# Second cross-attention by four quarters of TensorE's array instead of one block matrix per batch row

## Chip, cores and metric

One core of one Trainium2 chip. The metric is the device time of the whole program in microseconds, as the median of a few runs. Smaller is better.

## The reference, cut to what matters

Two layers, each a gated cross-attention over a short context and a mixture of experts. Tokens: 4 batch rows of 512, 128 wide. Context: 77 keys for each batch row. The second cross-attention has 16 heads of 8 channels, masks keys beyond a valid length (69 of 77 here), and sends its result through a 128 x 128 output matrix:

```
x = x + tanh(g_xattn[0]) * xattn0(layernorm(x), ctx)         # 8 heads of 64
x = x + tanh(g_ffn[0])   * experts0(layernorm(x))            # 8 experts, the best one
x = x + tanh(g_xattn[1]) * xattn1(layernorm(x), ctx, valid)  # 16 heads of 8
x = x + tanh(g_ffn[1])   * experts1(layernorm(x))            # 8 experts, the best two

# xattn1
q, k, v = x @ Wq[h], ctx @ Wk[h], ctx @ Wv[h]                # per head h
scores  = where(key > valid, -1e6, q @ k.T / sqrt(8))
out     = concat_h(softmax(scores) @ v) @ Wo
```

## The kernel before

Everything is fp32, except the mask rows and the routing, which are bf16. The 2048 tokens are 16 tiles of 128 rows. One program for each engine is written out by hand, in one order, with semaphores; the stages follow each other as: products of the context with the weights (`pe_products`), first attention, first routing, first experts, second attention, second routing, second experts, sum and store.

Both attentions are one function for each engine (`pe_attention` L648, `act_attention` L534, `dve_attention` L458, `pool_attention` L622). They are software pipelines over steps `t`: in step `t` an engine does stage `k` for tile `t - k`, with the stages of L436: statistics of the row, its reciprocal root (ScalarE, logarithm and exponential), normalised row (GpSimd), scores, softmax, sums, values, residual, the same three for the second norm, router product, logits. Each engine's order in a step is the order of the code, so an instruction that waits holds back all behind it on its engine.

To work on the full array, heads are folded into a block matrix per batch row. For the second attention `score_mat1` holds `Wq_h k_h` for all 16 heads, so a tile's scores are one product of its normalised row (`xn_t`) with 128 x 1232 columns, in three PSUM banks of 308, 462 and 462 columns (L689 to L703); a mask row (`drop`, one contracted row, L698) is added ahead of each. VectorE takes the maximum and subtracts it, bank by bank (L473, L481), ScalarE takes the exponential (L598), VectorE sums it (L500) and takes the reciprocal, GpSimd multiplies (L619). TensorE turns the probabilities in ten chunks of 128 rows and less (L663, groups of four, four and two, in banks 4 and 5; the third group waits until ScalarE has copied the first out of bank 4, L659), ScalarE copies them (L570), and ten products with `value_mat1`, into which the output matrix is folded, give the attention's output (L722). VectorE adds it to the residual (L492) and takes the statistics of rows (L516 to L532).

The block matrices are made in `24` parts (`pe_part` L395, `act_part` L416): VectorE builds the value blocks at the start (L378 to L379), GpSimd the key blocks in the first steps of the first attention (L646); TensorE multiplies a part, ScalarE copies it. Nine parts lie in the steps of the first attention (L591, L728), seven in the first routing (L853 to L871, L885 to L915), five behind the first experts (L1346 to L1349), and three in the first steps of the second attention, whose scores wait for all 24 (L688).

The first routing finds the rows of each expert slot: `at_row` by VectorE and ScalarE (L809 to L868), sixteen row products by TensorE (L910), read by VectorE (L815); then GpSimd gathers rows (L933).

## Time and profile before

| | us |
|---|---|
| median of three runs | 465.54 |
| the three runs | 464.72, 465.54, 468.51 |
| span of the profiled execution, first to last instruction | 467.1 |
| TensorE busy | 383.1 (82%) |
| VectorE busy | 292.0 (63%) |
| GpSimd busy | 248.6 (53%) |
| ScalarE busy | 198.7 (43%) |

The profile is of one execution; its own time is not listed apart from its span. Its times are us from the first instruction. Stages in it: first attention from about 32 to 97, first routing to 114, first experts to 182, second attention to 326, second routing to 345, second experts to 445. A busy share is an average over stages with different limits, so the stretches are read one by one. In the rows PE is TensorE, PEld its weight load, DVE VectorE, ACT ScalarE, POOL GpSimd; an fp32 product is two passes, so two instructions.

### The profile page before, as it was taken

To read this page: it belongs to the slowest core of one execution; us is meant where nothing else is said; L and a number is where in the kernel's file an instruction comes from. 1 tells how busy PE (TensorE), PEld (TensorE's weight loads), DVE (VectorE), ACT (ScalarE), POOL (GpSimd) and SP (SyncE) were. 2 spreads that over 40 slices of the span, in tenths; PEclk is the share of its full clock that TensorE was granted. 3 is DMA by queue.
4 is the path that set the end of the run, shared out by engine and by line. 5 is a ranking of instruction groups with operands and counts; after the bars stand their busy time and mean duration, and the time that the engine had idled before them with its cause. 6 is when DMAs were issued, how large, how long until landed. Compare 5 with 4: busy or idle time off the path is not lost.

```text
span 467.1 us, 8347 instructions
## 1 busy us (share of the span) xinstructions
PE 383.1 (82%) x2534; PEld 306.0 (66%) x2535; DVE 292.0 (63%) x780; ACT 198.7 (43%) x544; POOL 248.6 (53%) x227
## 2 busy tenths in 40 slices
PE   2879999977999999779999999986159988888800
PEld 1557888754999996226667676675049978777700
DVE  1668889855555552385877877774856654545524
ACT  3456777645223332332454464453504423232322
POOL 0398868603677754232446455350247777777722
PEclk9989999976999999795999999999558999999955
DMA  7890000000111110940000000000001111111153
GB/s 224 319 316 10 12 19 18 25 23 11 43 50 46 45 39 31 318 131 1 0 13 8 12 13 6 13 12 24 0 23 47 52 51 51 55 46 51 51 166 124
DMA packets 19347, 29.17 MB, mean 62 GB/s; under 512 B 4349, under 2 KB 11313, under 8 KB 19185
## 3 DMA queue, kind: packets, MB, share of 16 engines
q1 hardware_dynamic: 14625, 19.56, 12.9%
q0 software_dynamic: 3968, 8.13, 5.3%
q10 hardware_dynamic: 720, 1.05, 0.6%
q8 instruction: 18, 0.29, 0.3%
q14 instruction: 16, 0.13, 0.1%
HBM read 21.52 MB, written 7.21 MB: 61 GB/s over the span
## 4 chain that ended last, share of the span: by engine, by line
PE 51%; POOL 22%; issue 12%; DVE 5%; DMA 5%; ACT 3%; SPq 0%; ACTq 0%; POOLq 0%; DVEq 0%
PE ps L989 12%; PE ps L701 9%; PE ps L722 8%; PE ps L999 6%; POOL y_scratch L940 6%; POOL xg L933 6%; PE ps L663 4%; POOL work L619 4%; POOL xn L632 3%; PE ps L698 3%; POOL xo L614 2%; DMA xg<-xn_scratch,ids_get 2%; PE ps L327 1%; DVE base L1407 1%; PE ps L405 1%
## 5 line engine op out<-in xcount | busy, mean ns | idle before, releaser
L989 PE MATMUL ps<-xg_t,score_mat 128*128 128x128 f32 x680 | 89.9, 282 | 0.5 <-DVE score_mat L1045 0.2
L619 POOL TENSOR_TENSOR work<-work,rec 128x616 f32<-128x616 f32 (+1 forms) x30 | 52.0, 1734 | 65.5 <-DVE rec L506 65.5
L989 PEld LDWEIGHTS ps<-xg_t,score_mat 128*128 128x128 f32 x680 | 82.7, 195 | 2.1 <-issue 1.3
L940 POOL DMA_INDIRECT y_scratch<-y_out,ids_put x62 | 64.2, 1035 | 29.0 <-DVE y_out L1068 16.0
L933 POOL DMA_INDIRECT xg<-xn_scratch,ids_get x62 | 61.7, 995 | 30.0 <-issue 17.1
L701 PE MATMUL ps<-score_mat,xn_t 128*128 128x462 f32 (+1 forms) x160 | 70.2, 538 | 1.8 <-ACT xn_t L553 1.7
L999 PE MATMUL ps<-w_down,work 128*128 x496 | 65.2, 275 | 0.1
L722 PE MATMUL ps<-value_mat,probs_t 128*128 128x128 f32 (+1 forms) x480 | 61.4, 281 | 1.1 <-ACT probs_t L570 1.1
L999 PEld LDWEIGHTS ps<-w_down,work 128*128 128x128 f32 x496 | 60.2, 192 | 0.3 <-issue 0.3
L722 PEld LDWEIGHTS ps<-value_mat,probs_t 128*128 128x128 f32 (+1 forms) x480 | 57.2, 194 | 2.0 <-ACT probs_t L570 1.4
L570 ACT COPY probs_t<-ps 128x512 f32<-128x512 f32 (+1 forms) x96 | 36.2, 430 | 52.0 <-PE ps L663 51.4
L481 DVE TENSOR_TENSOR work<-ps,mx 128x308 f32<-128x308 f32 (+1 forms) x80 | 39.0, 537 | 25.3 <-ACT work L598 24.8
L1014 ACT COPY xg_t<-ps 128x128 f32<-128x128 f32 x62 | 16.5, 266 | 76.1 <-PE ps L979 76.1
L473 DVE TENSOR_REDUCE mx<-ps 128x4 f32<-128x308 f32 (+1 forms) x80 | 39.2, 527 | 10.2 <-PE ps L701 9.8
L1045 DVE COPY score_mat<-shared 128x512 f32 (+1 forms) x62 | 33.3, 539 | 18.4 <-issue 10.7
L1060 DVE TENSOR_TENSOR work<-ps,b_up 128x512 f32<-128x512 f32 x39 | 26.9, 690 | 24.6 <-PE ps L989 24.5
L663 PE MATMUL ps<-k_sb,work 128*128 128x128 f32 (+1 forms) x240 | 35.7, 281 | 5.3 <-POOL work L619 4.3
L663 PEld LDWEIGHTS ps<-k_sb,work 128*128 128x128 f32 (+1 forms) x240 | 27.9, 142 | 14.1 <-issue 6.3
L701 PEld LDWEIGHTS ps<-score_mat,xn_t 128*128 128x128 f32 x160 | 26.0, 195 | 16.8 <-issue 7.8
L500 DVE TENSOR_REDUCE rec<-work 128x8 f32<-128x616 f32 (+1 forms) x32 | 35.4, 1105 | 0.0
L1053 DVE TENSOR_TENSOR work<-ps,work 128x512 f32<-128x512 f32 x23 | 15.9, 692 | 25.8 <-PE ps L989 15.8
L598 ACT ACTIVATE work<-work 128x616 f32<-128x616 f32 (+1 forms) x32 | 30.7, 960 | 3.0 <-DVE work L481 3.0
(158 smaller groups left out, 522.7 us busy)
## 6 DMA issues: line engine op xcount, KB each, us to landing
shared<-in_w SPq DMA_DIRECT2D x1, 4096.0 KB, 18.8
xn_scratch<-xo SPq DMA_DIRECT2D x32, 64.0 KB, 1.6
shared<-in_w SPq DMA_DIRECT2D x1, 2048.0 KB, 11.4
base<-y_scratch SPq DMA_DIRECT2D x6, 256.0 KB, 3.8
res<-in_x SPq DMA_DIRECT2D x1, 1024.0 KB, 7.0
xg<-xn_scratch,ids_get POOLq DMA_INDIRECT x62, 2.6
y_scratch<-y_out,ids_put POOLq DMA_INDIRECT x62, 2.3
wkv_sb<-in_wkv SPq DMA_DIRECT2D x1, 512.0 KB, 3.9
```

What stands on the lines that cost most here:

```text
L473: last = nc.vector.tensor_reduce(mx[:, h:h + hn], ps[:, bank, 0:hn * NKEY].rearrange("p (h k) -> p h k", k=NKEY), AX.X, ALU.max)
L481: nc.vector.tensor_tensor(sub[:, h * NKEY:(h + hn) * NKEY].rearrange("p (h k) -> p h k", k=NKEY), ps[:, bank, 0:hn * NKEY].rearrange("p (h ...
L500: nc.vector.tensor_reduce(rec[:, i % 2, 0, 0:L.heads], expd[i % 2][:, 0:L.cols].rearrange("p (h k) -> p h k", k=NKEY), AX.X, ALU.add).then ...
L570: last = nc.scalar.copy(probs_t[0:size, run[0]:run[-1] + 1, :], ps[0:size, 4 + g % 2, k * P:(k + len(run)) * P].rearrange("p (c n) -> p c ...
L619: tensor_tensor(e, e, spread(rec[:, i % 2, 1, 0:layer.heads], [P, layer.heads, NKEY], 2), ALU.mult).then_inc(att.probs, 1)
L663: last = nc.tensor.transpose(ps[0:size, 4 + g % 2, k * P:(k + 1) * P], expd[i % 2][:, a:a + size], ident)
L701: nc.tensor.matmul(dst, xn_t[:, i % 2, :], score_mat[L.n][:, i // TPB, h * NKEY:(h + hn) * NKEY], start=(L.n == 0), stop=True).then_inc(s. ...
L722: last = nc.tensor.matmul(pv_ps, probs_t[0:size, c, :], value_mat[L.n][0:size, i // TPB * per + c, :], start=(c == 0), stop=(c == per - 1))
L933: pool.indirect_dma_start(xg[:, t % RING, :], None, xn_dram, bass.IndirectOffsetOnAxis(ap=ids_get[:, t:t + 1].bitcast(U32), axis=0)).then_ ...
L940: pool.indirect_dma_start(y_dram, bass.IndirectOffsetOnAxis(ap=ids_put[:, j:j + 1].bitcast(U32), axis=0), y_out[:, j % RING, :], None).the ...
L989: last = nc.tensor.matmul(bank[:, c % 4 * P:(c % 4 + 1) * P], w_slot[:, q, c * P:(c + 1) * P], xg_t[:, q, :], start=True, stop=True)
L999: last = nc.tensor.matmul(down_bank(q), hid_t[:, (par - 3) % RING, c, :], w_down[:, ds(e, 1), c, :], start=(c == 0), stop=(c == 3))
```

## The change

The second attention gets functions of its own, `pe_second_attention`, `act_second_attention`, `dve_second_attention` and `pool_second_attention`; the first keeps the old ones, without the parts. No block matrix is multiplied out any more. Heads are taken in four groups of four, 32 channels each. A tile's normalised row is first multiplied by `Wq` (`q_ps`, copied to `q_t`); scores of group `g` are a product over the 32 rows of group `g` with `key_blk` (308 columns, keys spread over the group's four heads), into bank `g`, so that the four products lie in four row quarters of the array; four mask rows stand ahead of them in the same quarters. Probabilities are turned in three chunks for each group, twelve transposes, and twelve value products of 32 output rows each go to the four column quarters of bank 7. The result (`o_t`, channels by tokens) goes through `Wo` in one more product in the next step.

VectorE's step begins with logits, base row, residual and the statistics, and ends with the maximum and the subtraction, each now one instruction over 1232 columns in four banks. ScalarE's step begins with the exponential of the tile that VectorE subtracted in the step before.

`key_blk` and the value blocks are built by GpSimd after its work in the first attention (eight instructions of 308 columns), the value blocks turned by TensorE in the first routing (twelve transposes), and copied by ScalarE with the gate (eight copies). Two memsets on GpSimd stand at the program's start.

On TensorE, in a step of the second attention, before: `score_mat`, `value_mat` are the block matrices, `drop` the mask rows, `k_sb` the identity of a transpose, `work` the probabilities, `rw` the router's weights.

```order
L698 MATMUL ps<-drop,kb_sb 128x462
L701 MATMUL ps<-score_mat,xn_t 128x462
L663 MATMUL ps<-k_sb,work 128x128
L663 MATMUL ps<-k_sb,work 80x128
L715 MATMUL ps<-rw,xo_t 128x8
L722 MATMUL ps<-value_mat,probs_t 128x128 x10
L676 MATMUL ps<-k_sb,xn 128x128
L679 MATMUL ps<-k_sb,xo 128x128
L663 MATMUL ps<-k_sb,work 128x128 x8
L698 MATMUL ps<-drop,kb_sb 128x308
L701 MATMUL ps<-score_mat,xn_t 128x308
```

The scores stand between the second and the third group of transposes, and each bank has its mask row right ahead. The same after the change (`wqkvo_sb` holds `Wq` at L864 and `Wo` at L825):

```order
L825 MATMUL ps<-wqkvo_sb,o_t 128x128
L833 MATMUL ps<-drop,kb_sb 128x308 x4
L836 MATMUL ps<-key_blk,q_t 128x308 x4
L845 MATMUL ps<-k_sb,xn 128x128
L850 MATMUL ps<-k_sb,xo 128x128
L817 MATMUL ps<-k_sb,work 128x128 x8
L864 MATMUL ps<-xn_t,wqkvo_sb 128x128
L817 MATMUL ps<-k_sb,work 52x128 x4
L875 MATMUL ps<-probs_t,value_blk 32x128 x12
L885 MATMUL ps<-rw,xo_t 128x8
```

Scores moved to the front of the step, masks stand together, and two products of 128 columns came in.

On VectorE, in a step of the second attention, before (`mx` maximum, `work` subtracted or exponential, `rec` sum and its reciprocal, `stats` and `mv` statistics):

```order
L492 TENSOR_TENSOR res<-ps,base 128x128
L495 TENSOR_TENSOR logits<-ps,rb 128x8
L500 TENSOR_REDUCE rec<-work 128x16
L506 RECIPROCAL rec<-rec 128x16
L516 SCALAR_TENSOR_TENSOR base<-base,coef,res 128x128
L519 BN_STATS stats<-base 128x6
L522 BN_STATS stats<-res 128x6
L527 BN_AGGR mv<-stats 128x2
L532 BN_AGGR mv<-stats 128x2
L473 TENSOR_REDUCE mx<-ps 128x4
L473 TENSOR_REDUCE mx<-ps 128x6 x2
L481 TENSOR_TENSOR work<-ps,mx 128x462 x2
```

and after:

```order
L689 TENSOR_TENSOR logits<-ps,rb 128x8
L693 SCALAR_TENSOR_TENSOR base<-base,coef,res 128x128
L697 TENSOR_TENSOR res<-ps,base 128x128
L700 BN_STATS stats<-base 128x6
L703 BN_STATS stats<-res 128x6
L708 BN_AGGR mv<-stats 128x2
L713 BN_AGGR mv<-stats 128x2
L717 TENSOR_REDUCE rec<-work 128x16
L722 RECIPROCAL rec<-rec 128x16
L730 TENSOR_REDUCE mx<-ps 128x16
L735 TENSOR_TENSOR work<-ps,mx 128x1232
```

The statistics moved ahead of the sum, which needs the exponential.

On TensorE in an early step of the first attention, the piece with a part (`wqkvo_sb,value_mat`) before:

```order
L676 MATMUL ps<-k_sb,xn 128x128
L679 MATMUL ps<-k_sb,xo 128x128
L663 MATMUL ps<-k_sb,work 128x128 x4
L663 MATMUL ps<-k_sb,work 104x128
L701 MATMUL ps<-score_mat,xn_t 128x308 x2
L715 MATMUL ps<-rw,xo_t 128x8
L722 MATMUL ps<-value_mat,probs_t 128x128 x5
L411 MATMUL ps<-wqkvo_sb,value_mat 128x128 x4
```

and after:

```order
L614 MATMUL ps<-k_sb,xn 128x128
L617 MATMUL ps<-k_sb,xo 128x128
L601 MATMUL ps<-k_sb,work 128x128 x4
L601 MATMUL ps<-k_sb,work 104x128
L632 MATMUL ps<-score_mat,xn_t 128x308 x2
L646 MATMUL ps<-rw,xo_t 128x8
L653 MATMUL ps<-value_mat,probs_t 128x128 x5
```

The part's products are gone; the rest stands as it stood.

The core of the diff:

```diff
+GROUPS, GH = 4, 4
+GK = GH * NKEY
+GCHUNKS = [(a, min(P, GK - a)) for a in range(0, GK, P)]
...
+        key_blk = sb("key_blk", [P, B, GK])
+        vt_blk = sb("vt_blk", [P, B, GK])
+        value_blk = sb("value_blk", [P, B, len(GCHUNKS), D])
...
+        def pool_build_blocks(pool):
+            pool.wait_ge(init.mask, KEPT)
+            wait_copied(pool, 9)
+            for rows, dst in ((1, vt_blk), (0, key_blk)):
+                for b in range(B):
+                    nc.gpsimd.tensor_tensor(dst[:, b, :].rearrange("p (h k) -> p h k", k=NKEY),
+                                            spread(kv1_t[:, rows, b * NKEY:(b + 1) * NKEY], [P, GH, NKEY], 1),
+                                            spread(kc("head_local"), [P, GH, NKEY], 2), ALU.mult).then_inc(blk.built, 1)
...
+        def pe_turn_blocks(pe):
+            for b, bank in enumerate(BLOCK_BANKS):
+                pe.wait_ge(blk.built, b + 1)
+                for c, (a, size) in enumerate(GCHUNKS):
+                    last = nc.tensor.transpose(ps[0:size, bank, c * P:(c + 1) * P], vt_blk[:, b, a:a + size], ident)
+                last.then_inc(blk.turned, 1)
...
+        def act_copy_blocks(act):
+            act.wait_ge(init.zero, 2)
+            for b, bank in enumerate(BLOCK_BANKS):
+                act.wait_ge(blk.turned, b + 1)
+                nc.scalar.activation(value_blk[:, b, 0:2, :], ps[:, bank, 0:2 * P].rearrange("p (c d) -> p c d", d=D),
+                                     ACT.Copy, scale=gate_t[:, 1:2])
+                rows = GCHUNKS[2][1]
+                nc.scalar.activation(value_blk[0:rows, b, 2, :], ps[0:rows, bank, 2 * P:3 * P], ACT.Copy,
+                                     scale=gate_t[0:rows, 1:2]).then_inc(blk.copied, 1)
...
+        q_ps, o_ps, out_ps = ps[:, 6, 2 * P:3 * P], ps[:, 7, 0:P], ps[:, 7, P:2 * P]
+        logit_2_ps = ps[:, 5, 0:E]
+        scores_ps = ps[:, 0:GROUPS, 0:GK].rearrange("p g (h k) -> p g h k", k=NKEY)
+        turn_banks = (4, 5, 4)
...
+        def dve_second_attention(dve):
+            s, L = att, LAYERS[1]
+            for t in STEPS_2:
...
+                i, = tiles(t, SOFTMAX_2)
+                if i is not None:
+                    dve.wait_ge(s.exp, seen + i + 1)
+                    nc.vector.tensor_reduce(rec[:, i % 2, 0, :], expd[i % 2].rearrange("p (h k) -> p h k", k=NKEY),
+                                            AX.X, ALU.add).then_inc(s.sum, 1)
+                    dve.wait_ge(s.sum, seen + i + 1)
...
+                    nc.vector.reciprocal(rec[:, i % 2, 1, :], rec[:, i % 2, 0, :]).then_inc(s.rec, 1)
...
+                i, = tiles(t, SCORES_2)
+                if i is not None:
+                    dve.wait_ge(s.scores, seen_twice + i + 1)
+                    nc.vector.tensor_reduce(mx[:, :].rearrange("p (g h) -> p g h", g=GROUPS), scores_ps, AX.X,
+                                            ALU.max).then_inc(s.max, 1)
+                    dve.wait_ge(s.max, seen + i + 1)
+                    if i >= 1:
+                        dve.wait_ge(s.exp, seen + i)
+                    nc.vector.tensor_tensor(by_head(sub), scores_ps,
+                                            spread(mx[:, :].rearrange("p (g h) -> p g h", g=GROUPS),
+                                                   [P, GROUPS, GH, NKEY], 3), ALU.subtract).then_inc(s.sub, 1)
...
+        def act_second_attention(act):
+            s, L = att, LAYERS[1]
+            nc.scalar.preload_act_table_set("natural_log_exp_and_others")
+            for t in STEPS_2:
+                i, = tiles(t, SOFTMAX_2)
+                if i is not None:
+                    act.wait_ge(s.sub, seen_twice + i + 1)
+                    nc.scalar.activation(expd[i % 2], sub, ACT.Exp, scale=L.scale).then_inc(s.exp, 1)
+                i, i_router = tiles(t, QUERY_2, ROUTER_2)
...
+                i, i_query = tiles(t, VALUES_2, QUERY_2)
+                for c in range(NC):
+                    if i is not None:
+                        size = GCHUNKS[c][1]
+                        act.wait_ge(s.turned, seen_twice + i * NC + c + 1)
+                        nc.scalar.copy(probs_t[0:size, c * GROUPS:(c + 1) * GROUPS, :],
+                                       ps[0:size, turn_banks[c], :].rearrange("p (g n) -> p g n", g=GROUPS)
+                                       ).then_inc(s.probs_t, 1)
+                    if c == 1 and i_query is not None:
+                        act.wait_ge(s.q, i_query + 1)
+                        nc.scalar.copy(q_t[:, i_query % 2, :], q_ps).then_inc(s.q_t, 1)
+                if i is not None:
+                    act.wait_ge(s.o, i + 1)
+                    nc.scalar.copy(o_t[:, :], o_ps).then_inc(s.o_t, 1)
...
+        def pe_second_attention(pe):
+            s = att
+            pe.wait_ge(ffn[0].y, LAYERS[0].slots)
+            pe.wait_ge(blk.built, 2 * B)
+            rows_of = [slice(32 * g, 32 * g + 32) for g in range(GROUPS)]
+            def turn_probs(i, c):
+                a, size = GCHUNKS[c]
+                for g in range(GROUPS):
+                    last = nc.tensor.transpose(ps[0:size, turn_banks[c], g * P:(g + 1) * P],
+                                               expd[i % 2][:, g * GK + a:g * GK + a + size], ident)
+                last.then_inc(s.turned, 1)
+            for t in STEPS_2:
+                i, = tiles(t, OUT_2)
+                if i is not None:
+                    pe.wait_ge(s.o_t, i + 1)
+                    nc.tensor.matmul(out_ps, o_t[:, :], wqkvo1_sb[:, 3, :], start=True, stop=True).then_inc(s.pv, 1)
+                i, = tiles(t, SCORES_2)
+                if i is not None:
+                    pe.wait_ge(s.q_t, i + 1)
+                    if i >= 1:
+                        pe.wait_ge(s.sub, seen_twice + i)
+                    for g in range(GROUPS):
+                        one = slice(32 * g, 32 * g + 1)
+                        nc.tensor.matmul(ps[:, g, 0:GK], kcb("ones")[one, :],
+                                         spread(drop[one, i // TPB, :], [1, GH, NKEY], 1), start=True, stop=False)
+                    for g in range(GROUPS):
+                        last = nc.tensor.matmul(ps[:, g, 0:GK], q_t[rows_of[g], i % 2, :],
+                                                key_blk[rows_of[g], i // TPB, :], start=False, stop=True)
+                    last.then_inc(s.scores, 1)
+                i, i_router = tiles(t, QUERY_2, ROUTER_2)
+                before = min(t - QUERY_2, NT)
+                if (i is not None or i_router is not None) and before >= 1:
+                    pe.wait_ge(s.q_t, before)
+                if i is not None:
+                    pe.wait_ge(s.xn, seen + i + 1)
+                    nc.tensor.transpose(xn_ps, xn[:, i % 2, :], ident).then_inc(s.xn_turned, 1)
+                if i_router is not None:
+                    pe.wait_ge(s.xo, seen + i_router + 1)
+                    if i_router >= 1:
+                        pe.wait_ge(s.xo_t, seen + i_router)
+                    nc.tensor.transpose(xo_ps, xo[:, i_router % RING, :], ident).then_inc(s.xo_turned, 1)
+                i_values, i_logits = tiles(t, VALUES_2, LOGITS_2)
+                if i_values is not None:
+                    pe.wait_ge(s.probs, seen + i_values + 1)
+                    if i_values >= 1:
+                        pe.wait_ge(s.probs_t, seen_twice + i_values * NC)
+                    turn_probs(i_values, 0)
+                    if i_logits is not None:
+                        pe.wait_ge(s.logit_out, seen + i_logits + 1)
+                    turn_probs(i_values, 1)
+                if i is not None:
+                    pe.wait_ge(s.xn_t, seen + i + 1)
+                    if i_router is not None:
+                        pe.wait_ge(s.xo_t, seen + i_router + 1)
+                    nc.tensor.matmul(q_ps, wqkvo1_sb[:, 0, :], xn_t[:, i % 2, :], start=True,
+                                     stop=True).then_inc(s.q, 1)
+                i = i_values
+                if i is not None:
+                    pe.wait_ge(s.probs_t, seen_twice + i * NC + 1)
+                    turn_probs(i, 2)
+                    if i >= 1:
+                        pe.wait_ge(s.res, seen + i)
+                    for c in range(NC):
+                        pe.wait_ge(s.probs_t, seen_twice + i * NC + c + 1)
+                        for g in range(GROUPS):
+                            last = nc.tensor.matmul(ps[rows_of[g], 7, 0:P], value_blk[:, i // TPB, c, rows_of[g]],
+                                                    probs_t[:, c * GROUPS + g, :], start=(c == 0),
+                                                    stop=(c == NC - 1))
+                    last.then_inc(s.o, 1)
+                if i_router is not None:
+                    pe.wait_ge(s.xo_t, seen + i_router + 1)
+                    if i_router >= 1:
+                        pe.wait_ge(s.logit_out, seen + i_router)
+                    if i_values is not None:
+                        pe.wait_ge(s.probs_t, seen_twice + i_values * NC + 2)
+                    nc.tensor.matmul(logit_2_ps, xo_t[:, i_router % 2, :], rw[:, 1, :], start=True,
+                                     stop=True).then_inc(s.logit, 1)
...
+            pe.wait_ge(blk.copied, B)
...
-                if layer.n == 0:
-                    pe.wait_ge(ffn[0].y, LAYERS[0].slots)
-                    for part in range(PARTS_ROUTED, PARTS_BETWEEN):
-                        pe_part(pe, part)
```

## Rows read from the trace of the kernel before

**Rows 1.** Busy us (and instructions) of each engine by stretch, granted clock, DMA.
```profile
core 0: us, PE busy (x) PEld busy (x) DVE busy (x) ACT busy (x) POOL busy (x), PEclk, DMA share, GB/s
...
114.00:182.00 68.00, 66.32 (x579) 64.62 (x577) 35.65 (x71) 20.90 (x49) 45.29 (x44) 1.00 0.13 43
189.00:221.00 32.00, 27.86 (x75) 12.78 (x76) 19.75 (x47) 10.12 (x26) 9.40 (x8) 0.74 0.47 149
221.00:307.00 86.00, 86.00 (x506) 58.67 (x506) 67.32 (x167) 42.65 (x123) 43.53 (x33) 1.00 0.03 9
```

**Rows 2.** Timeline, TensorE in one tile: start, us, engine, line, operation, tiles, shapes, count.
```profile
246.97 2.48 PE L722 MATMUL ps<-value_mat,probs_t 128*128 128x128 f32 x20
...
249.51 1.03 PE L663 MATMUL ps<-k_sb,work 128*128 128x128 f32 x8
...
251.43 0.37 PE L698 MATMUL ps<-drop,kb_sb 1*128 1x462 bf16 x1
...
251.73 1.04 PE L701 MATMUL ps<-score_mat,xn_t 128*128 128x462 f32 x2
...
252.70 0.37 PE L698 MATMUL ps<-drop,kb_sb 1*128 1x462 bf16 x1
```

**Rows 3.** Timeline of ScalarE and VectorE in the same tile, idle time and releaser in brackets.
```profile
247.35 0.30 ACT L577 ACTIVATE rs<-mv,k_sb 128x1 f32<-128x1 f32 x1
...
247.98 1.21 ACT L598 ACTIVATE work<-work 128x1232 f32<-128x1232 f32 x1
...
249.29 1.57 DVE L481 TENSOR_TENSOR work<-ps,mx 128x462 f32<-128x462 f32 x3 [1.29 <-ACT work L598]
...
249.71 0.27 ACT L556 COPY xn_t<-ps 128x128 f32<-128x128 f32 x1 [0.52 <-PE ps L679]
...
250.20 1.07 ACT L570 COPY probs_t<-ps 128x512 f32<-128x512 f32 x2
...
251.05 1.43 DVE L500 TENSOR_REDUCE rec<-work 128x16 f32<-128x1232 f32 x1
...
252.68 0.26 DVE L516 SCALAR_TENSOR_TENSOR base<-base,coef,res 128x128 f32<-128x128 f32 x1
...
253.60 1.54 DVE L473 TENSOR_REDUCE mx<-ps 128x4 f32<-128x308 f32 x3
```

**Rows 4.** Timeline of VectorE: first and sixteenth subtraction, last logits of the second attention.
```profile
200.14 1.57 DVE L481 TENSOR_TENSOR work<-ps,mx 128x462 f32<-128x462 f32 x3
...
307.29 1.57 DVE L481 TENSOR_TENSOR work<-ps,mx 128x462 f32<-128x462 f32 x3 [1.66 <-ACT work L598]
...
325.47 0.17 DVE L495 TENSOR_TENSOR logits<-ps,rb 128x8 f32<-128x8 f32 x1 [0.80 <-PE ps L715]
```

**Rows 5.** Timeline of TensorE: products of 64 rows, and of 128 rows, 308 columns.
```profile
24.78 4.21 PE L341 MATMUL ps<-score_mat,wout_sb 64*128 64x308 f32 x16
...
64.55 1.30 PE L701 MATMUL ps<-score_mat,xn_t 128*128 128x308 f32 x4
```

**Rows 6.** Busy us by stretch as in rows 1, while the 64-row products run.
```profile
25.10:28.40 3.30, 3.30 (x15) 2.41 (x12) 2.10 (x6) 2.22 (x5) 3.15 (x3) 0.50 1.03 375
```

**Rows 7.** Timeline of VectorE: subtractions of the fourth, eleventh and thirteenth tile, first attention.
```profile
42.43 0.86 DVE L481 TENSOR_TENSOR work<-ps,mx 128x308 f32<-128x308 f32 x2 [0.33 <-ACT work L598]
...
70.99 0.86 DVE L481 TENSOR_TENSOR work<-ps,mx 128x308 f32<-128x308 f32 x2 [0.39 <-ACT work L598]
...
77.84 0.86 DVE L481 TENSOR_TENSOR work<-ps,mx 128x308 f32<-128x308 f32 x2
```

**Rows 8.** Timeline of the start: GpSimd's first norms beside VectorE's block builds.
```profile
19.28 6.53 POOL L632 TENSOR_SCALAR xn<-res,mv,rs 128x128 f32<-128x128 f32 x2 [18.85 <-ACT rs L585]
19.32 5.58 DVE L380 TENSOR_TENSOR value_mat<-kv_t,k_sb 128x1232 f32<-128x1232 f32 x4
```

**Rows 9.** Timeline of the first routing: VectorE's rows, a block part, the result read.
```profile
106.78 2.25 DVE L810 TENSOR_SCALAR work<-kb_sb,pos_f 128x128 bf16<-128x128 bf16 x10
...
109.51 1.88 PE L405 MATMUL ps<-score_mat,wqkvo_sb 128*128 128x462 f32 x2 [2.09 <-ACT value_mat L426]
...
112.04 0.18 DVE L815 COPY ids_f<-ps 128x23 f32<-128x23 f32 x1 [3.02 <-PE ps L910]
```

More of the change, by code:

```diff
@@ L366, in copy_turned @@
                         size, k = L.chunks[run[0]][1], run[0] - group[0]
-                        last = copy(value_mat[0][0:size, b * 5 + run[0]:b * 5 + run[-1] + 1, :],
+                        last = copy(value_mat[0:size, b * 5 + run[0]:b * 5 + run[-1] + 1, :],
                                     ps[0:size, 2 + 2 * (b % 2) + g, k * P:(k + len(run)) * P
@@ new lines, in pool_attention @@
+        def pool_attention(pool, steps):
+            s, L = att, LAYERS[0]
+            for t in steps:
+                i, = tiles(t, NORM_A)
+                if i is not None:
+                    pool.wait_ge(s.rs_a, i + 1)
+                    if i >= 2:
+                        pool.wait_ge(s.xn_turned, i - 1)
+                    nc.gpsimd.tensor_scalar(xn[:, i % 2, :], res[:, i, :], mv[:, i % 4, 0:1], rs[:, i % 4, 1:2],
+                                            ALU.subtract, ALU.mult).then_inc(s.xn, 1)
+                i, = tiles(t, NORM_B)
+                if i is not None and i < DVE_NORMS:
+                    norm_b(pool, nc.gpsimd.tensor_scalar, 0, i)
+                i, = tiles(t, SUMS)
+                if i is not None and i < NT - 1:
+                    pool.wait_ge(s.rec, i + 1)
+                    probabilities(nc.gpsimd.tensor_tensor, L, i)
@@ new lines, in sp_attention @@
+        def sp_attention(sp, layer):
+            s, seen = att, layer.n * NT
+            for i in range(NT):
+                sp.wait_ge(s.xo, seen + i + 1)
+                sp.dma_start(xn_tiles[:, i, :], xo[:, i % RING, :]).then_inc(stored(s)[i % RING], 16)
+        (ROWS_2, RSTD_A_2, NORM_A_2, QUERY_2, SCORES_2, SOFTMAX_2, VALUES_2, OUT_2, RSTD_B_2, NORM_B_2, ROUTER_2,
+         LOGITS_2) = range(12)
+        STEPS_2 = range(NT + LOGITS_2)
+        NC = len(GCHUNKS)
+        seen, seen_twice = NT, 2 * NT
@@ L884, in pe_route @@
             flat = pick_b[:, :, :].rearrange("p t e -> p (t e)")
-            if layer.n == 0:
-                for part in range(PARTS_EARLY, PARTS_PICKED):
-                    pe_part(pe, part)
             pe.wait_ge(r.picked, 1)
@@ L900, in pe_route @@
             if layer.n == 0:
-                for part in range(PARTS_PICKED, PARTS_PLACED):
-                    pe_part(pe, part)
+                pe_turn_blocks(pe)
             pe.wait_ge(r.hit, 1 + layer.choices)
@@ L912, in pe_route @@
             last.then_inc(r.ids, 1)
-            if layer.n == 0:
-                for part in range(PARTS_PLACED, PARTS_ROUTED):
-                    pe_part(pe, part)
         def gathered(f):
```

508 lines of the change are left out of this document (245 added, 263 removed).

## The prediction

> **What bounds the kernel now.** I read the busy table by stretches first, then the timeline of one tile of the second attention, then its two ends, and only then the first attention and the start. In the table [rows 1] the reader is to see that TensorE is busy all of 221 to 307 us at a granted clock of 1.00, while VectorE has 67.3 of 86, ScalarE 42.7 and GpSimd 43.5: that stretch is TensorE's. The timeline shows why [rows 2]. One tile takes about 7.2 us, and its columns account for that: eight transposes take 1.03 with their tail, one every 0.11: twelve of them 1.3. A 128-column product is two passes, and twenty passes take 2.48 with their tail, one every 0.11: ten products 2.2. The two wide score banks start 1.27 us apart (251.43, 252.70), of which the columns are 0.19 (mask row) and 0.77 (two passes of 0.385); the other 0.3 is the change from a one-row product to a full one and back, 0.15 to 0.16 a change. So: 1.3 + 2.2 + scores and masks 2.6 + six changes 0.95 + router 0.2 = 7.2. VectorE meanwhile waits 1.29 us in each tile for the exponential [rows 3], because ScalarE reaches it only after TensorE's last group of transposes.
>
> **The second attention, tile by tile.** Its start and end are in [rows 4]: the first subtraction starts at 200.14, the sixteenth at 307.29, so 107.15/15 = 7.14 a tile, the last logits 18.2 after that.
>
> TensorE after the change: output product 0.22, query product 0.22, fourteen transposes 1.54, router 0.2. Four mask rows of 308 columns and four score products of 308 columns in two passes each stand in four row quarters; twelve value products stand in four column quarters. No row shows quarters. The nearest one shows halves: sixteen passes of 64 rows and 308 columns take 4.21 us [rows 5], most of them at the lower clock, 0.50 [rows 6]. A 308-column pass starts every 0.26 us at the full clock (four in 1.30 with their tail, [rows 5]), so 0.51 at the lower one; sixteen in a row would be 8.2. Two halves did run side by side. The bounds for quarters are therefore: all four together, masks 0.13, scores 0.51, values 6 x 0.11 = 0.65; or one after another, 0.51, 2.06, 2.6. I take the first, by the nearest row. With four changes of tiling at 0.16 the tile is 4.1 us of TensorE, or 8.0 serially, against 7.2 now.
>
> The Trainium skill ("TensorEngine Tiling (Array Packing)", section Tiling Modes, Key Properties) says that changing the tiling mode, not just the tile, drains the array. The trace agrees as far as it goes: 0.15 to 0.16 us lost at each change here, and the new tile has four changes where the old has six, so by this rule the change loses nothing.
>
> What is late next is the loop of VectorE and ScalarE. The new VectorE step is: logits, base row, residual, two statistics, sum, reciprocal, maximum, subtraction; ScalarE's begins with the exponential. The scores' wait for the subtraction now stands near the front of TensorE's step, so all its transposes and value products, and ScalarE's copies after them, are queued behind it. From one subtraction to the next: handover 0.05 (an estimate, half of the next), exponential 1.21, handover 0.10 (249.19 to 249.29), sum and reciprocal 1.63 (251.05 to 252.68), maximum, subtraction [rows 3]. Maximum and subtraction are now one instruction each over 1232 columns in four banks; three cost 1.54 and 1.57 now, one sum of this width 1.43; I take 1.47 each (bounds 1.43 and 1.6). Sum: 0.05 + 1.21 + 0.10 + 1.63 + 1.47 + 1.47 = 5.93. The small work, 0.92 (252.68 to 253.60) and 0.2 for residual and logits, lies beside the exponential (1.36), which is what "statistics first" does; if ScalarE comes late, this cover is gone and the lateness is paid in full.
>
> Does ScalarE come late? Its step: exponential 1.21, then it waits for the transposes behind the scores, two copies of at most 0.27 each, chunk copies at 0.53 each (1.07 for two), the query copy, the third chunk (its transposes wait for the first chunk's copy), the output copy behind the value products, four small ones 0.63 (247.35 to 247.98) [rows 3]. Added up from these durations and TensorE's above, from the subtraction's end: scores done 1.05, first copies 1.6, first chunk 2.1, third chunk copied 4.0, value products 4.35, output copy 4.9, end 5.4. That is 0.5 short of 5.93, so the exponential is on time. GpSimd's work per tile stays as it is, 43.5 of 86 us or 3.7 a tile [rows 1]. I take 6.0 a tile; bounds 5.7 (VectorE's bare work, 1.12 + 1.63 + 2.94) and 7.0.
>
> The ends. The first tile's base arrives at the same time. The first subtraction ends at 201.7 now, held up by the five leftover block parts and three score banks at the lower clock (0.74 in this stretch, [rows 1]). After, by the same durations from the base's arrival at 189.1: normalised row 191.5, turned and copied 192.0, query and its copy 193.1, scores at the lower clock 194.9, maximum and subtraction 198, so 3.7 gained (bounds 0 and 5). TensorE has less to do there, so I leave the lower clock on for the first full tiles and charge 8.3 and 7.0 for two of them: 15 periods = 11 x 6.0 + 2 x 6.05 + 8.3 + 7.0 = 93.4, 13.8 gained. The tail from the last subtraction's end to the last logits is 16.8 now; after: exponential 1.3, sum and reciprocal 1.6, last multiplication 1.5, turn, copies and values 3.4, output and residual 0.7, statistics, norm, router 3.5 = 12, 4.8 gained. Second attention: 3.7 + 13.8 + 4.8 = 22.3.
>
> **The rest.** Nine block parts leave the first attention. With them the subtractions at 42.43 and 70.99 lie seven tiles apart, 28.56 us; without them two tiles are 6.85 (70.99 to 77.84), 3.43 each [rows 7]: 28.56 - 24.0 = 4.6 gained (bounds 3 and 6, since GpSimd's four block builds go from the first tiles too). At the start VectorE's 5.58 us of builds go; beside them GpSimd's two norms took 6.53, 3.3 each instead of 0.8 [rows 8]. The first transpose comes 2.5 earlier, but ScalarE's copies of the score products hold the scores, so I count 1 (0 to 2.5). Two clearing instructions on GpSimd stand before its first work and cost nothing: it is idle until 19.28.
>
> In the first routing the row products wait for two block parts that wait for ScalarE (idle 2.09 before 109.51); VectorE had its rows ready at 109.03 and reads the result at 112.04 [rows 9]. Without the parts it would read at 109.5: 2.5 gained. The new builds on GpSimd, eight of 308 columns, lie in its idle time before routing, the twelve transposes beside VectorE's positions, the eight ScalarE copies beside the first gather. But those parts were also TensorE's work just before the experts, which then ran at 1.00 from 114 on [rows 1]; without it the first slots start at the lower clock. I give back 2: net 0.5 (bounds -1.5 and 2.5).
>
> **Sum.** 22.3 + 4.6 + 1 + 0.5 = 28.4. The profiled span is 467.1; of the three listed times only 468.51 is longer, so 1.4 lies around the span at most. 468.5 - 28.4 = 440.1 for such an execution; the median, 465.54, is 3.0 below it, so 437.
>
> **Rivals.**
> 1. The clock drops in the second attention. For: TensorE has 3.5 us of columns in 6 us, less than in any stretch at 1.00 here, with about 1 us of idle time before each tile's scores; in 189 to 221, where it was busy 27.9 of 32 us, the row shows 0.74. Against: 114 to 182 and 221 to 307 hold 1.00 [rows 1]. At 1.2 GHz the tile is 7 us of columns, changes and the wait for the third chunk: 8.0. If half the tiles run so, 15 us of the 28 go: 452. If all do: 467, no change. The Trainium skill ("TensorE: Matmul & The Clock Gate", section "HAM oscillation — how this bites in real kernels") says that waits between bursts of products bring the clock back to half; by that rule this rival is the likelier the longer the idle time, and the trace shows it at the starts of stages alone.
> 2. Column quarters don't overlap, only row quarters do (no row shows columns). Values 2.6 instead of 0.65, 1 to 1.2 us longer to the output copy after cover: 7.0 a tile, 452.
> 3. Slower: quarters run one after another on this kernel, rows and columns. TensorE 8.0 plus 0.4 of waiting for the third chunk's copy: 8.4, 15 x 1.26 = 19 more in the tiles; first attention, start, fill and routing give back 10: 474. It decides from 7.8 us a tile on. Against it: [rows 5].
>
> **Chances.** Forecast 0.55 (alone 429 to 446), clock low for half the tiles 0.15 (452), columns serial 0.12 (452), clock low throughout 0.08 (467), all serial 0.10 (474). About 1% is what a measurement of this kernel can tell from no change, so faster is 0.55 + 0.15 + 0.12 = 0.82, same 0.08, slower 0.10. The range reaches from 428 (5.7 a tile, routing and start at their upper bounds) to 458.
>
> **What would show it.** In the new profile: subtractions of 1232 columns 6.0 apart; no idle time of VectorE before them but 0.2 to 0.3 before the sum, put down to the exponential; four score products starting within some tens of ns of each other, and so the value products; TensorE's busy share about 0.7 and the clock 1.00 from the fourth tile on; subtractions of the first attention 3.4 apart from the start; row products of the first routing right behind VectorE's last row. I am wrong if the score products start 0.26 apart, if the clock is 0.50 in the steady tiles, or if ScalarE's end of step comes after the subtraction.

## The result and the profile after

The changed kernel takes 438.5 us (median of 4 runs, 436.0 to 439.8), the kernel before 467.0 beside it (4 runs); the ratio is 0.938, 95% interval 0.933 to 0.944. Predicted were 437 us, 428 to 458. The profiled execution has a span of 434.2 us (436.0 as timed), against 467.1 in the profile before.

The same stages in the traces, each cut at a start that all have (gained is before less the first after):

| from, to | before | after | after, second profile | gained | predicted |
|---|---|---|---|---|---|
| start to the first subtraction | 33.66 | 31.40 | 30.88 | 2.3 | 1 |
| first attention, 15 periods | 53.87 | 49.41 | 50.03 | 4.5 | 4.6 |
| to the first gather (routing) | 25.63 | 24.24 | 24.76 | 1.4 | 2.5 |
| to the first base row (experts) | 75.91 | 77.72 | 78.17 | -1.8 | -2 |
| to the first subtraction (fill) | 11.07 | 7.62 | 7.62 | 3.4 | 3.7 |
| second attention, 15 periods | 107.15 | 89.08 | 88.92 | 18.1 | 13.8 |
| to the last logits (tail) | 18.18 | 13.88 | 15.84 | 4.3 | 4.8 |
| to the end | 141.7 | 140.9 | 141.1 | 0.8 | 0 |

That is 32.9 for this pair of executions, 28.5 between the medians. The second profile is of another execution of the changed kernel, of 439.1 us, close to the median; by it 29.8 are gained. Fill and periods of the second attention are the same in both, the tail is 2.0 longer.

First the busy time by stretches (columns as in [rows 1]): the first experts, the fill, the steady tiles.

```profile
112.00:172.00 60.00, 59.88 (x533) 59.67 (x533) 32.60 (x63) 18.49 (x43) 38.51 (x37) 0.99 0.14 43
...
180.00:192.00 12.00, 3.93 (x22) 1.99 (x24) 6.73 (x18) 2.98 (x13) 3.36 (x4) 0.50 0.90 294
...
212.00:281.00 69.00, 58.17 (x646) 40.04 (x645) 63.58 (x113) 48.93 (x132) 43.05 (x33) 0.93 0.04 12
```

The bound has moved: where TensorE was busy all the time [rows 1], VectorE now has 63.6 of 69 us and TensorE 58.2. The timeline of one tile (start, duration, idle time and releaser in brackets) shows the new loop, and answers to [rows 2, 3]:

```profile
232.03 1.44 DVE L735 TENSOR_TENSOR work<-ps,mx 128x1232 f32<-128x1232 f32 x1
...
233.50 1.23 ACT L747 ACTIVATE work<-work 128x1232 f32<-128x1232 f32 x1 [0.84 <-DVE work L735]
...
233.62 0.32 PE L833 MATMUL ps<-drop,kb_sb 1*128 1x308 bf16 x4 [1.03 <-DVE work L735]
...
233.75 0.70 PE L836 MATMUL ps<-key_blk,q_t 32*128 32x308 f32 x8
...
234.77 1.44 DVE L717 TENSOR_REDUCE rec<-work 128x16 f32<-128x1232 f32 x1 [0.16 <-ACT work L747]
...
236.41 1.38 DVE L730 TENSOR_REDUCE mx<-ps 128x16 f32<-128x1232 f32 x1
...
236.48 1.16 PE L875 MATMUL ps<-probs_t,value_blk 128*32 128x128 f32 x24
...
237.82 1.44 DVE L735 TENSOR_TENSOR work<-ps,mx 128x1232 f32<-128x1232 f32 x1
...
238.39 0.20 ACT L787 ACTIVATE rs<-rs 128x1 f32<-128x1 f32 x1
```

From subtraction to subtraction 5.79. In this tile VectorE waits 0.16, for the exponential, and for nothing else; TensorE waits 1.03 for the subtraction. Eight passes of the score products take 0.70, where four full-height ones of the same width took 1.30 [rows 5]: the four quarters ran side by side (in the records of single products they start within 25 ns). So did the values: 24 passes in six groups of four, 0.11 to 0.13 apart but for one wait of 0.36 for the third chunk. ScalarE ends its step at 238.59, 0.7 before the next exponential at 239.29.

The chain of work that ended last (start, us, what; the view of 192 to 281 us) says the same. A tile of 5.79 is these four pieces:

```profile
233.50 1.24 ACT work L747
234.77 1.45 DVE rec L717
236.41 1.39 DVE mx L730
237.82 1.45 DVE work L735
```

Only in the four longer tiles named below does it run through the transposes on TensorE, as here:

```profile
222.95 1.71 PE ps L817 x8
```

The ends, for [rows 4], and two subtractions of the first attention (tiles 5 and 11), for [rows 7]:

```profile
190.39 1.44 DVE L735 TENSOR_TENSOR work<-ps,mx 128x1232 f32<-128x1232 f32 x1
...
279.47 1.44 DVE L735 TENSOR_TENSOR work<-ps,mx 128x1232 f32<-128x1232 f32 x1
...
293.35 0.17 DVE L689 TENSOR_TENSOR logits<-ps,rb 128x8 f32<-128x8 f32 x1 [0.74 <-PE ps L885]
```

```profile
43.74 0.86 DVE L446 TENSOR_TENSOR work<-ps,mx 128x308 f32<-128x308 f32 x2
...
64.06 0.86 DVE L446 TENSOR_TENSOR work<-ps,mx 128x308 f32<-128x308 f32 x2
```

The fifteen periods are eleven of 5.79 and four of 6.26 to 6.43; ahead of each of the four lies a stretch at the granted clock 0.50, the level of 1.2 GHz (from the start of the stage to 201.6; 222.1 to 225.5, and two more of 3.4 us like it).

### The profile page after: what moved, and what is told of

It reads as the page before. It is cut to its first block, busy times and chain, and to the rows that moved or that the text cites. A ratio compares the mean times of both kernels' runs of the same rounds, so it can differ in the third digit from the quotient of the medians.

```text
span 434.2 us, 8475 instructions
## 1 busy us (share of the span) xinstructions
PE 327.6 (75%) x2650; PEld 269.6 (62%) x2651; DVE 284.4 (65%) x712; ACT 200.0 (46%) x540; POOL 240.7 (55%) x233
## 4 chain that ended last, share of the span: by engine, by line
PE 40%; DVE 19%; POOL 15%; issue 9%; ACT 9%; DMA 5%; SPq 0%; DVEq 0%; ACTq 0%; POOLq 0%
PE ps L1132 13%; POOL y_scratch L1082 7%; PE ps L1142 6%; POOL xg L1075 6%; DVE work L735 4%; DVE mx L730 4%; DVE rec L717 4%; PE ps L653 3%; ACT work L747 3%; PE ps L632 3%; PE ps L817 3%; PE ps L1055 2%; PE ps L601 2%; PE ps L332 1%; POOL work L567 1%
## 5 line engine op out<-in xcount | busy, mean ns | idle before, releaser
L1122 PE MATMUL ps<-k_sb,xg 128*128 128x128 f32 x62 | 19.4, 313 | 18.3 <-DMA xg<-xn_scratch,ids_get 17.5
L817 PE MATMUL ps<-k_sb,work 128*128 128x128 f32 (+1 forms) x192 | 31.3, 307 | 2.1 <-ACT probs_t L763 1.6
L1163 ACT ACTIVATE work<-ps 128x512 f32<-128x512 f32 x23 | 13.7, 597 | 36.8 <-PE ps L1132 36.8
L763 ACT COPY probs_t<-ps 128x512 f32<-128x512 f32 (+1 forms) x48 | 26.8, 585 | 6.5 <-PE ps L817 5.9
L1169 ACT ACTIVATE work<-work 128x512 f32<-128x512 f32 x39 | 24.7, 633 | 3.8 <-DVE work L1203 3.8
L717 DVE TENSOR_REDUCE rec<-work 128x16 f32<-128x1232 f32 x16 | 23.0, 1436 | 4.9 <-ACT work L747 4.8
L578 POOL TENSOR_SCALAR xn<-res,mv,rs 128x128 f32<-128x128 f32 x16 | 13.2, 823 | 22.4 <-ACT rs L535 22.4
L747 ACT ACTIVATE work<-work 128x1232 f32<-128x1232 f32 x16 | 19.6, 1228 | 10.9 <-DVE work L735 10.9
L1122 PEld LDWEIGHTS ps<-k_sb,xg 128*128 128x128 f32 x62 | 9.2, 148 | 23.9 <-DMA xg<-xn_scratch,ids_get 20.5
L730 DVE TENSOR_REDUCE mx<-ps 128x16 f32<-128x1232 f32 x16 | 22.1, 1382 | 2.1 <-PE ps L836 2.1
```

The lines of the kernel that those rows point to most:

```text
L717: nc.vector.tensor_reduce(rec[:, i % 2, 0, :], expd[i % 2].rearrange("p (h k) -> p h k", k=NKEY), AX.X, ALU.add).then_inc(s.sum, 1)
L730: nc.vector.tensor_reduce(mx[:, :].rearrange("p (g h) -> p g h", g=GROUPS), scores_ps, AX.X, ALU.max).then_inc(s.max, 1)
L747: nc.scalar.activation(expd[i % 2], sub, ACT.Exp, scale=L.scale).then_inc(s.exp, 1)
L817: last = nc.tensor.transpose(ps[0:size, turn_banks[c], g * P:(g + 1) * P], expd[i % 2][:, g * GK + a:g * GK + a + size], ident)
L1122: nc.tensor.transpose(turn_bank(q), xg[:, par, :], ident).then_inc(f.turned, 1)
```

## Experiments

My theory: the tile is VectorE's loop, subtraction, exponential, sum, maximum; TensorE fits under it only because the quarters run side by side, and the loop is short only because the small work lies beside the exponential. Rivals: one of the two halves is the whole gain; and, for what was lost, the clock. The unedited kernel measured 438.5 above and 439.1 beside the last two kernels. "Fifteen periods" below run from the first to the sixteenth exponential of the second attention: 89.1 in the changed kernel (88.9 in its second profile), 108.4 before.

**Row quarters in line.**
```diff
-one = slice(32 * g, 32 * g + 1)
+one = slice(0, 1)
-q_t[rows_of[g], ...], key_blk[rows_of[g], ...]
+q_t[rows_of[0], ...], key_blk[rows_of[0], ...]
```


> The changed kernel with all four mask rows and all four score products of the second attention taken from the first row quarter, so they stand in line (the scores of three quarters are then those of the first heads again; the output is another one). In the changed kernel masks and scores take 0.83 us from the first mask row to the end of the scores; in line they should take 4 x 0.13 + 8 x 0.26 = 2.6 and a tail, some 1.9 more. ScalarE ends its step 0.83 us ahead of the next exponential, so 1.07 of lateness is left in each tile, and since a late exponential delays only every second subtraction in full, 0.55 to 1.1 more a tile. Theory 1 (concurrency of row quarters is what makes TensorE's step fit under the loop of VectorE and ScalarE): 6.3 to 6.9 us a tile, 446 to 455 us. Rival (VectorE's order and the four-bank instructions are the whole gain, TensorE has room): 5.8 a tile, 438.


Measured: 473.0 and 483.6 us (2 runs), 18 us and more above the range; fifteen periods 121.8 in the faster one. The score products took 2.23 and the mask rows 0.70 (0.70 and 0.32 above):
```profile
263.29 0.70 PE L833 MATMUL ps<-drop,kb_sb 1*128 1x308 bf16 x4
...
263.83 2.23 PE L836 MATMUL ps<-key_blk,q_t 32*128 32x308 f32 x8
```
Busy time by stretches of this run:
```profile
195.00:253.00 58.00, 53.55 (x300) 36.30 (x301) 37.45 (x65) 24.13 (x59) 21.59 (x17) 0.67 0.06 18
254.00:291.00 37.00, 35.95 (x317) 24.57 (x318) 30.43 (x57) 23.77 (x69) 20.67 (x17) 1.00 0.04 10
291.00:318.00 27.00, 26.69 (x168) 18.48 (x167) 16.37 (x24) 12.08 (x29) 9.77 (x8) 0.68 0.03 9
```
Where the clock is 1.00 the tile is 6.78, as expected, and the rival is out. What I had not expected is the rest: the clock is 0.67 for most of the time, though TensorE is busy 99% of the last stretch, and tiles in the two stretches at the low clock take 7.9 to 10.6.

**Column quarters in line.**
```diff
-nc.tensor.matmul(ps[rows_of[g], 7, 0:P], ..., start=(c == 0), ...)
+nc.tensor.matmul(ps[rows_of[0], 7, 0:P], ..., start=(c == 0 and g == 0), ...)
```


> The changed kernel with all twelve value products of a tile written into the first column quarter, as one accumulation (another output), so they stand in line. They take 1.16 us now, with 0.36 of waiting for the third chunk; in line 24 passes of 0.11 = 2.64 and a tail, 1.6 more. Theory 1 (column quarters run side by side and are needed): ScalarE's step ends 0.8 too late, 0.4 to 0.8 more a tile, and 1.6 in each of the last two value steps: 446 to 453 us. Rival (value products lie beside other work): 5.8 a tile, 438 to 441.


Measured: 448.9 us (2 runs), tiles 6.45, fifteen periods 97.0. In its timeline the values take 2.81 instead of 1.16, and ScalarE waits for them:
```profile
223.31 2.81 PE L875 MATMUL ps<-probs_t,value_blk 128*32 128x128 f32 x24
...
226.15 0.27 ACT L771 COPY o_t<-ps 128x128 f32<-128x128 f32 x1 [2.16 <-PE ps L875]
```
As expected. The clock was 1.00 all through 204 to 292 us, unlike in the run before it.

**Both in line.**


> Both edits: masks, scores and values all in line in one quarter (another output). TensorE's step grows from some 4.6 to 8.1 us and becomes the bound itself. Theory 1 and the prediction's third rival: 8.1 to 8.4 us a tile, 35 to 40 us more than the changed kernel, 474 to 479 us, slower than the kernel before. If the quarters gave only part of the gain: 452 to 465.


Measured: 499.7 us (2 runs; 1.072 of the kernel before, interval 1.056 to 1.088), fifteen periods 143.9:
```profile
216.00:340.00 124.00, 122.19 (x726) 95.96 (x725) 72.98 (x126) 54.42 (x143) 46.49 (x35) 0.86 0.02 7
```
TensorE is the bound, and without the quarters the change is slower than the kernel before. Its best tiles take 8.2 to 8.4, as expected; half of them take 9.5 to 9.8, and the total is 20 us above what was expected. In this stretch the clock fell to 0.50 nine times, mostly for 3.4 us; that these falls make the longer tiles is likely, but was not tested.

**Statistics back behind the sum.**
```diff
-base row, residual, statistics; sum, reciprocal; maximum, subtraction
+sum, reciprocal; base row, residual, statistics; maximum, subtraction
```


> The changed kernel with base row, residual and the four statistics instructions on VectorE moved back behind the sum and the reciprocal, ahead of the maximum; nothing else. Theory 1 (the loop subtraction, exponential, sum, maximum bounds the tile, and the small work lies beside the exponential): the 1.0 to 1.1 us of small work joins the loop, VectorE waits 1.0 more for the exponential, 6.7 to 6.9 us a tile, 13 to 16 us more: 451 to 455 us. Rival (TensorE's step still bounds the tile, and the order of VectorE hardly matters): 5.8 to 6.0 a tile, 438 to 441.


Measured: 454.2 us (2 runs), tiles 6.81, fifteen periods 100.7. VectorE's timeline, one tile:
```profile
229.99 1.44 DVE L693 TENSOR_REDUCE rec<-work 128x16 f32<-128x1232 f32 x1 [1.30 <-ACT work L747]
...
231.63 0.26 DVE L706 SCALAR_TENSOR_TENSOR base<-base,coef,res 128x128 f32<-128x128 f32 x1
...
232.62 1.41 DVE L730 TENSOR_REDUCE mx<-ps 128x16 f32<-128x1232 f32 x1
```
The wait for the exponential is back (1.30 instead of 0.16), and the 1.0 from 231.63 to 232.62 stands in the loop. The order of VectorE is worth some 15 us on top of the quarters (the fifteen periods account for 12).

**The same order in the kernel before.** Sum and reciprocal behind the statistics, nothing else changed.


> The kernel before with one part of the change alone: in the second attention VectorE takes base row and statistics ahead of the sum and the reciprocal. TensorE is busy all of that stretch at the full clock there, 7.2 us a tile, and VectorE waits 1.29 us a tile for the exponential. Theory 1 (each half of the change needs the other: with whole-array products TensorE is the bound, so the order of VectorE gives nothing): within 1 us of the kernel before, tiles of 7.1 to 7.3. Rival (the loop of VectorE and ScalarE held the old tile too): 6.2 to 6.8 a tile, 6 to 14 us less.


Measured: 472.0 against 468.1 us (ratio 1.006, 1.002 to 1.011; 10 and 13 runs); steady tiles 6.95 to 7.28, as before:
```profile
225.00:309.00 84.00, 84.00 (x490) 57.00 (x490) 65.77 (x162) 41.33 (x122) 42.75 (x33) 1.00 0.03 9
```
TensorE is still busy all the time. So neither half is the gain by itself: quarters alone, with VectorE's old order, reach 454, the order alone nothing. The 4 us more lie in the first three tiles (29.3 against 25.1 by exponentials; the clock was 0.50 from 195 to 223); why, I did not pursue. Not tried without the quarters were the new orders of TensorE (scores first) and ScalarE (exponential first); with TensorE busy 84.00 of 84 us they could gain there only by shortening its own work.

**One instruction a bank.** Maximum and subtraction as loops over the four banks.


> The changed kernel with maximum and subtraction as four instructions each, one a bank of 308 columns, instead of one over 1232. Two of 308 took 0.85 and 0.86 us in the first attention, so four should take 1.70 and 1.72 instead of 1.38 and 1.44: 0.6 more a tile if VectorE's loop bounds it (6.4 a tile, 9 us more, 447 us). Rival (TensorE or ScalarE bounds the tile): 0 to 3 more, 438 to 441.


Measured: 442.2 us (2 runs), tiles 6.17, fifteen periods 93.4:
```profile
215.35 1.56 DVE L731 TENSOR_REDUCE mx<-ps 128x4 f32<-128x308 f32 x4
...
216.95 1.63 DVE L738 TENSOR_TENSOR work<-ps,mx 128x308 f32<-128x308 f32 x4
```
Four instructions in a row cost 0.18 and 0.19 more than one over four banks, not 0.3; all of it is paid in the tile (6.17 against 5.79), so the loop through VectorE is the bound.

**Nine parts put back into the first attention.**
```diff
+four products of 128x128 on TensorE, one scaled copy of 512 columns on ScalarE, in steps 4 to 12
```


> The changed kernel with nine parts put back into steps 4 to 12 of the first attention: each four products of 128x128 on TensorE into an idle bank and one scaled copy of 512 columns on ScalarE ahead of the exponential, their results unused; no block builds. Theory (the parts' TensorE and ScalarE time, 0.9 and 0.67 us, was what stretched the first attention): nine tiles grow by 0.6 to 0.9, the first attention's fifteen periods from 49.4 to 54 or so, 4 to 5 us more: 442 to 444. Rival (GpSimd's and VectorE's block builds beside the first tiles were the cost, or the parts had been hidden): under 1.5 more.


Measured: 446.4 us (2 runs); the first attention's fifteen periods, by exponentials, 55.8 (50.6 in the changed kernel, 55.3 before). The parts account for the whole gain there. The total is 2 us above what was expected: in the profiled run (447.7) 144.7 us lie behind the last logits, where nothing was edited, against 140.9 above.

**Idle products, first routing.** Products of the identity by itself, read by nobody: 34 in the waits of the routing and two in each last step of the first attention.


> The changed kernel with idle products on TensorE (identity by identity, into a bank nobody reads then): two in each of the last steps of the first attention, 34 in the waits of the first routing and before the first gather lands. The granted clock there is 0.50 from 92 to 113 us. Theory 1 (the clock is what the first routing and the first experts gave back): the sixteen row products take 0.8 to 0.9 instead of 2.45, and the first slots of the experts run at the full clock, 1.8 us: 3 to 3.5 us less, 435 us for a median of 438.5. Rival (the clock costs nothing there, the waits for VectorE and the gather end last): 0, or 0.5 to 2 more from the idle products themselves.


Measured: 440.0 us (6 runs, 436.6 to 441.8): no gain. The row products took 2.41 at the full clock, as against 2.45 at 0.50: ten follow VectorE's rows, 0.16 apart, the other six stand 0.125 apart. From the first gather to the first base row 76.6, 1.1 less than 77.7; the last idle products ended after the first gathered rows were there.

**Idle products, second attention.**
```diff
 pe.wait_ge(blk.built, 2 * B)
+idle_products(36)
...
+idle_products(3)
 pe.wait_ge(s.sub, seen_twice + i)
```


> The changed kernel with 36 idle products while TensorE waits for the y rows at the start of the second attention, and three in each tile while it waits for the subtraction. The clock is 0.50 from 178 to 202 us and then falls for some us about every fourth tile, and the tile after each fall is 0.5 to 0.6 longer (6.26 to 6.43 instead of 5.79; four of them and the third tile's). Theory 1 (the clock, not VectorE, makes these): all tiles 5.8, 2.5 us less, and 1.5 less before the first subtraction: 434 to 436 for a median of 438.5. Rival (the idle products get in the way of the score products): tiles of 5.9 to 6.2, 440 to 445.


Measured: 435.4 us (6 runs, 433.6 to 437.0; 0.932 of before, 0.928 to 0.937, which still overlaps the changed kernel's 0.933 to 0.944). From the base row to the first exponential 7.9 instead of 9.1; fourteen periods are 5.8 and one, behind a stretch at 0.50, is 6.89. The falls in the steady tiles are gone.

**Both places, and narrow idle products.** These two ran with the unedited kernel on one chip; that one took 439.1 us (5 runs; 0.9385 of before, 0.9353 to 0.9417); 436 to 440 were expected.


> The changed kernel with idle products in both places tried before: in the waits from the end of the first attention to the first gather (now 18 passes behind the row products instead of 32, since those ended 1.1 us after the first gathered rows had landed), 42 instead of 36 while the y rows are awaited, three in each tile. If the clock is what the first experts, the fill and the tiles after each fall gave back, the gains add: experts 1.5 to 2.2, fill 1.2, tiles 1.1 to 1.8, so 4 to 5 us less than the unedited kernel of this call. Rival (each place merely shifts the wait to the gather or to VectorE): within 2 us of it.


Measured: 436.1 us (5 runs; 0.9318, 0.9287 to 0.9349): 3.1 less than the unedited one, between the 4 to 5 of the expectation and the 2 of its rival, and the two intervals don't meet. So it beats both kernels. The experts' part of its gain is small (77.5 against 78.2); the fill gives 1.1, the fifteen periods 1.0, the tail 2.0, where the unedited run had a fall of the clock (0.50 from 285.8 to 289.2).


> As the run with 36 idle products at the start of the second attention and three in each tile, but each idle product now takes 32 rows instead of 128: the same columns, the same time on TensorE. With all scores in one row quarter the clock fell often (0.67 over 58 us at a busy share of 0.92), with all values in one column quarter never. If the time in which TensorE is busy keeps the clock up, this run's tiles are all 5.8 and its median equals that of the run with 128 rows (435). If products of few rows don't keep it up, the falls stay: a longer tile of 6.3 to 6.4 about every fourth, 438 to 440.


Measured: 439.0 us (3 runs), and neither branch as written: in the tiles the falls were gone (1.00 from 206 to 283), but at the start 32-row idle products did not do what those of 128 rows did. First this run, then the one with 128 rows:
```profile
178.00:183.00 5.00, 5.00 (x29) 5.00 (x28) 0.05 (x1) 0.00 (x0) 0.02 (x1) 0.57 0.41 116
183.00:195.00 12.00, 10.58 (x49) 8.36 (x49) 5.79 (x17) 2.83 (x12) 2.59 (x3) 0.50 0.99 330
```
```profile
178.00:186.00 8.00, 7.83 (x71) 7.63 (x69) 1.31 (x5) 0.45 (x2) 1.23 (x2) 1.00 0.45 138
```
The 36 products took 13.3 us, most of them at the lower clock, against 8.3 with 128 rows. They ran past the arrival of the rows, and from the base row to the first exponential 12.8 us passed instead of 9.1.

## Why the prediction was right, and where it was off

- **The new bound and its period: right.** Forecast 5.93 from durations, taken as 6.0; measured 5.79: maximum 1.38 and subtraction 1.44 where I took 1.47 each. The chain and the runs with quarters in line and with the old order show the reason to be the one given. One term was too small without harm: TensorE's 4.1 us a tile and share of 0.7 came out as 0.84 of the steady stretch, some 4.9 a tile, tails of its groups included.
- **Two slow first full tiles (8.3 and 7.0): wrong, the largest miss,** 3.2 of the 4.3 us by which the periods were better. At 0.50 the first two periods were 5.79; in these steps TensorE has no values yet. The clock was back at 1.00 at 201.6, so no full tile ran at 0.50 from end to end: the third was 6.28 (6.72 in the second profile, where the clock came back at 203.9). A fall of 3.4 us within a full tile makes ScalarE only 0.6 late: the subtraction was done at 227.07, and the exponential came at 227.73:

```profile
227.73 1.22 ACT L747 ACTIVATE work<-work 128x1232 f32<-128x1232 f32 x1
```

- **Rival 1 (clock): half right.** The clock does fall in the steady tiles, which I had ruled out from the fourth on, but it is low there for 3.4 of some 24 us in the profile above, and a fall costs 0.5 to 0.6, not 2 a tile; the four longer tiles cost 2.2 in all. The Trainium skill ("TensorE: Matmul & The Clock Gate", section "HAM oscillation — how this bites in real kernels") says that waits between bursts bring the clock back to half. Filling the 1 us of waiting in each tile removed the falls, which agrees; the falls with score products in line, where TensorE was busy 0.99 of a stretch at 0.68, it does not explain.
- **Rivals 2 and 3 (quarters in line): rightly out,** but rival 3's price of 474 was too low: 499.7. In both runs with row quarters in line the clock fell in the tiles, in the one with column quarters alone it did not; why is open. Rival 2's 452 measured 449, in part by luck: its tile was 6.45 where 7.0 was priced, and the tail was longer.
- **Fill, first attention: right,** 3.4 for 3.7, and 4.5 (3.8 in the second profile) for 4.6. **Tail: 4.8 forecast, 4.3 and 2.3 measured.** The forecast has no term for a low clock there; in the second profile it fell to 0.50 from 285.8 to 289.2, within the tail, and in the first not before the tail's end.
- **First routing: 2.5 forecast, 1.4 measured** (0.9 in the second profile). The failed step is "it would read at 109.5", half a microsecond behind VectorE's rows: six of the sixteen products are left by then, 0.125 apart, and VectorE reads 1.18 behind its last row (102.75 to 103.93). In the kernel before all sixteen ran in a row behind the block part, in 0.82:

```profile
111.18 0.82 PE L910 MATMUL ps<-slot_rhs,work 128*128 128x46 bf16 x16
```

Why the six stand wider apart is open; the clock is not the reason, since at 1.00 they did too.

- **Experts: -2 forecast, -1.8 measured: right, and for its reason.** The first slot's products took 3.62 at 0.50, where 1.95 is usual, which is 1.7; in the second profile the first two slots took 3.62 and 2.68, 2.4 more than usual, and the stage lost 2.3. Idle products gave back only a part (1.1 and 0.7 in the two runs that had them there). The rows for these two, in the changed kernel's timeline, for [rows 9]:

```profile
100.81 1.94 DVE L961 TENSOR_SCALAR work<-kb_sb,pos_f 128x128 bf16<-128x128 bf16 x10
...
101.44 2.45 PE L1055 MATMUL ps<-slot_rhs,work 128*128 128x46 bf16 x16 [0.43 <-DVE work L961]
...
103.93 0.18 DVE L966 COPY ids_f<-ps 128x23 f32<-128x23 f32 x1 [1.18 <-PE ps L1055]
...
109.36 3.62 PE L1132 MATMUL ps<-xg_t,score_mat 128*128 128x128 f32 x16
```

- **Start: 1 forecast, 2.3 in this pair; open.** In eleven more executions of edits that leave the code up to there as it is, the first exponential starts between 31.8 and 35.6 us (32.3 in the profile above), so one pair says nothing about 1 us. Their mean with it is 33.1; the kernel before and the one with VectorE's order alone have 34.6 and 34.5.
- **The sum** of 28.4 beside 28.5 between the medians is closer than its terms, and that is luck. The periods' 4.3 too little is in both profiles of the changed kernel; the routing (1.1 to 1.6 too much) and the tail (0.5 to 2.5) take most of it back. The profiled pair gives 32.9 in part because the profile after is of that kernel's fastest run, 2.5 below its median; the second profile gives 29.8.

## What to carry to other kernels

When TensorE is the bound because small heads were folded out to the full array, splitting it into quarters pays only as far as the loop behind it is short: order that engine so that its small work lies in the wait for its partner, and try both together; here, in the fifteen periods, the quarters alone gave 7.7 of 19.3 us and the order alone nothing. Before charging a low clock to a stage, look at what TensorE has to do in it.

## What was not expected of the hardware

TensorE's busy share in the profile did not tell its clock here. With score products of 32 rows in line it was busy 0.99 of a stretch at 0.68; with value products of 128 rows in line 85.8 of 88 us at 1.00; 36 idle products of 32 rows, without a gap, ran at 0.50 where those of 128 rows ran at 1.00, while with three of 32 rows in each tile the tiles ran at 1.00 (206 to 283 us).
